# First products of chunk 1 in the prologue, rows turned one tile further ahead, two tiles' rows loaded first, a pair as last tile

### Which function is being tuned?

```python
h = onehot(x) @ W                                   # 4 x 1024 tokens, D = 192
# Mamba block
xn = layernorm(layernorm(h), ln_w, ln_b)
xin, res = split(xn @ in_proj_w.T)                  # 384 + 384
u = silu(causal_conv(xin, 4 taps) + conv_b)
dt, B, C = split(u @ x_proj_w.T, [48, 16, 16])
delta = softplus(dt @ dt_proj_w.T + dt_proj_b)
h_t = exp(delta_t * A) * h_(t-1) + delta_t * B_t * u_t    # 16 states
y = (sum_n C[n] * h[n] + u * D) * silu(res)
h = h + y @ out_proj_w.T
# mixture of 8 experts, the best 2 of each token
tokens = layernorm(h, gamma, beta)
probs = softmax(tokens @ router_w); topw, topi = top_k(probs, 2)
out = sum_e gate_e * (silu(tokens @ w1[e]) @ w2[e]) # 192 -> 768 -> 192
h = h + out
```

### What does the change do?

- Prologue: the two transposes of chunk 1 stand around the dt products; VectorE takes them out (to `xm_a`, `xm_b`) ahead of its first correction; IN0 and IN1 of chunk 1 follow at once; the gate rows 1 and 2 of chunk 0 go to `decay_ps` and are taken out by ScalarE. Convolution 0 of chunk 1 stands ahead of the broadcast for step 2, convolutions 1 and 2 in steps 0 and 1.
- Expert stage: `turn_rows(j + 2)` stands ahead of `first_product(j + 1)`, and on ScalarE `move(j + 2)` ahead of `silu(j + 1)`; the rows of tiles 0 and 1 are loaded before any weights; the single is the first of each block of four, so that the last tile is a pair.
- At the end of the last chunk, five spins stand ahead of the last sum; two spins ahead of the first turn are gone.

```diff
 def number_uses():
-    order += [(0, u) for u in ("RES0", "XP", "RES1", "RES2")]
+    order += [(0, u) for u in ("RES0", "XP")]
...
-        entry = ... (PAIRS + j // EVERY if j % EVERY == EVERY - 1 else j - j // EVERY)
+        entry = ... (PAIRS + j // EVERY if j % EVERY == 0 else j - j // EVERY - 1)
...
# SyncE
-            for j in range(4):
+            for j in range(2):
+                load_rows(j)
+            for j in range(2):
+                load_weights(j)
+            for j in range(2, 4):
                 load_rows(j)
                 load_weights(j)
...
# ScalarE
+            def first_gate_rows(m):
+                act.wait_ge(first_gates, m)
+                nc.scalar.activation(gres[:, 0, m, :], decay_ps[:, m - 1, :], ACT.Copy)\
+                    .then_inc(gates_taken, 1)
...
             last_part(0)
-            norm_out(1, 0)
-            norm_out(1, 1)
+            xin_out(1, 0)
+            xin_out(1, 1)
+            for m in (1, 2):
+                first_gate_rows(m)
...
             move(0)
             move(1)
+            silu(0)
+            post_norm_rows(NCH - 1)
             for j in range(NT):
-                silu(j)
-                if j == 0:
-                    post_norm_rows(NCH - 1)
...
                 if j + 2 < NT:
                     move(j + 2)
+                if j + 1 < NT:
+                    silu(j + 1)
...
# TensorE
+                    if not more and n == N - 1:
+                        pe.wait_ge(dbu_ready, NCH * N + 1)
+                        spin(5, ident[:, :])
...
-                    if not begun and n < MT:
-                        convolve(1, n)
+                    if not begun and n == 0:
+                        convolve(1, 1)
+                    if more and n == 1:
+                        convolve(c + 1, 2)
...
             project_x(0)
-            spin(1, ident[:, :])
+            turn(1, 0)
             pe.wait_ge(dt_ready, 1)
             for m in range(MT):
                 nc.tensor.matmul(y_ps[:, m, :], ...)   # dt
-            project_in(0, "RES1", MT + 1)
-            project_in(0, "RES2", MT + 2)
-            spin(4, ident[:, :])
+            turn(1, 1)
+            spin(1, ident[:, :])
+            project_in(1, "IN0", 0)
+            project_in(1, "IN1", 1)
+            for m in (1, 2):
+                nc.tensor.matmul(decay_ps[:, m - 1, :], w_in_a[...], xn_a[:, :], start=True, stop=False)
+                nc.tensor.matmul(decay_ps[:, m - 1, :], w_in_b[...], xn_b[:, :],
+                                 start=False, stop=True).then_inc(first_gates, 1)
             broadcast_b(0, 0)
-            for part in range(2):
-                turn(1, part)
-            project_in(1, "IN0", 0)
+            skip(0)
             broadcast_b(0, 1)
-            project_in(1, "IN1", 1)
-            skip(0)
+            project_in(1, "IN2", 2)
+            convolve(1, 0)
             broadcast_b(0, 2)
-            project_in(1, "IN2", 2)
...
-            spin(2, ident[:, :])
             turn_rows(0)
             project_out(NCH - 1, 0)
             turn_rows(1)
             project_out(NCH - 1, 1)
             first_product(0)
...
+                if j + 2 < NT:
+                    turn_rows(j + 2)
                 if j + 1 < NT:
                     first_product(j + 1)
                 if j == 1:
                     post_turn(NCH - 1, 1)
-                if j + 2 < NT:
-                    turn_rows(j + 2)
                 second_product(j)
...
# VectorE, ahead of first_correction(0); its own two gate copies are gone
+            for part, (what, dst, rows) in enumerate((("TA", xm_a, P), ("TB", xm_b, DH))):
+                k, uses = pre_use(1, what)
+                dve.wait_ge(filled[k], uses + 1)
+                nc.vector.tensor_scalar(dst[:, :], work[k][0:rows, :], ln_w[part], ln_b[part],
+                                        ALU.mult, ALU.add).then_inc(freed[k], 1)
```

More of the change, by code:

```diff
@@ L331, in mamba_moe @@
             first_normed = sem("first_normed")
+            first_gates = sem("first_gates")
+            gates_taken = sem("gates_taken")
             first_filled = sem("first_filled")
@@ L400, in mamba_moe @@
         EVERY = PAIRS // SINGLES + 1
-        entry = list(range(FIRST)) + [FIRST + (PAIRS + j // EVERY if j % EVERY == EVERY - 1 else j - j // EVERY)
+        entry = list(range(FIRST)) + [FIRST + (PAIRS + j // EVERY if j % EVERY == 0 else j - j // EVERY - 1)
                                       for j in range(REST)]
@@ L804, in scan_chunk @@
                 act.wait_ge(delta_ready, c + 1)
+                if c == 0:
+                    act.wait_ge(gates_taken, 2)
                 for n in range(N):
@@ L813, in scan_chunk @@
                                              scale=a_neg[:, m, n:n + 1]).then_inc(decay_ready, 1)
[L814 to L819, removed]
+                    if not begun and n == 0:
+                        xin_out(1, 2)
                     if not more and n == 3:
@@ L829, in scan_chunk @@
                     if more:
-                        if begun and n in (1, 2):
+                        if n in (1, 2):
                             conv_out(c + 1, n - 1)
@@ L955, in _ @@
                     add_residual(NCH - 1)
-                    post_norm_out(NCH - 1, 1)
                 if j == 2:
@@ L962, in _ @@
                     move(j + 2)
+                if j + 1 < NT:
+                    silu(j + 1)
+                if j == 1:
+                    post_norm_out(NCH - 1, 1)
         @block.tensor
@@ L1004, in project_in @@
                 k = claim(pre_use(c, u))
-                nc.tensor.matmul(work[k][:, :], w_in_a[:, m * P:(m + 1) * P], xn_a[:, :], start=True, stop=False)
-                nc.tensor.matmul(work[k][:, :], w_in_b[:, m * P:(m + 1) * P], xn_b[:, :], start=False, stop=True)\
+                x_a, x_b = (xm_a, xm_b) if c == 1 else (xn_a, xn_b)
+                nc.tensor.matmul(work[k][:, :], w_in_a[:, m * P:(m + 1) * P], x_a[:, :], start=True, stop=False)
+                nc.tensor.matmul(work[k][:, :], w_in_b[:, m * P:(m + 1) * P], x_b[:, :], start=False, stop=True)\
                     .then_inc(filled[k], 1)
@@ L1110, in scan_chunk @@
                         skip(c)
+                    if not more and n == N - 1:
+                        pe.wait_ge(dbu_ready, NCH * N + 1)
+                        spin(5, ident[:, :])
                     if n >= N - 2:
                         accumulate(c, n)
-                    if not begun and n < MT:
-                        convolve(1, n)
+                    if not begun and n == 0:
+                        convolve(1, 1)
+                    if more and n == 1:
+                        convolve(c + 1, 2)
                     if begun:
-                        if more and n == 1:
-                            convolve(c + 1, 2)
                         if n in (2, 3):
@@ L1124, in scan_chunk @@
                     if more:
-                        if n == 4:
+                        if n == (4 if begun else 3):
                             project_in(c + 1, "RES0", MT)
@@ L1169, in _ @@
                     .then_inc(first_filled, 1)
-            project_in(0, "RES1", MT + 1)
-            project_in(0, "RES2", MT + 2)
-            spin(4, ident[:, :])
+            turn(1, 1)
[3 more added lines that the diff above has]
+            for m in (1, 2):
+                nc.tensor.matmul(decay_ps[:, m - 1, :], w_in_a[:, (MT + m) * P:(MT + m + 1) * P], xn_a[:, :],
+                                 start=True, stop=False)
+                nc.tensor.matmul(decay_ps[:, m - 1, :], w_in_b[:, (MT + m) * P:(MT + m + 1) * P], xn_b[:, :],
+                                 start=False, stop=True).then_inc(first_gates, 1)
             broadcast_b(0, 0)
-            for part in range(2):
-                turn(1, part)
-            project_in(1, "IN0", 0)
+            skip(0)
             broadcast_b(0, 1)
-            project_in(1, "IN1", 1)
-            skip(0)
+            project_in(1, "IN2", 2)
+            convolve(1, 0)
             broadcast_b(0, 2)
-            project_in(1, "IN2", 2)
             for c in range(NCH):
@@ L1314, in first_correction @@
                                                ALU.max, ALU.subtract).then_inc(first_max, 1)
[L1316 to L1320, removed]
             def first_end(m):
@@ L1569, in _ @@
             norm_moments(2)
+            for part, (what, dst, rows) in enumerate((("TA", xm_a, P), ("TB", xm_b, DH))):
[3 more added lines that the diff above has]
+                                        ALU.mult, ALU.add).then_inc(freed[k], 1)
             first_correction(0)
             first_correction(1)
-            first_gate_rows(1)
             first_correction(2)
@@ L1576, in _ @@
             first_end(1)
-            first_gate_rows(2)
             first_end(2)
```

### What did one profiled run look like?

The page is one execution under the profiler, slowest core; times in us unless marked ns, Lnnn a source line. Parts: engine busy times, 40 slices in busy tenths (PEclk is TensorE's granted clock), DMA queues, the critical chain, the costliest instruction groups (busy, mean ns, idle before and its releaser), DMA issues.

```text
span 1223.4 us, 14218 instructions
## 1 busy us (share of the span) xinstructions
PE 1088.6 (89%) x4470; PEld 633.1 (52%) x4470; DVE 848.2 (69%) x1301; ACT 657.5 (54%) x1114; POOL 702.9 (57%) x347
## 2 busy tenths in 40 slices
PE   9898889889889899988988987868799999999995
PEld 3343334334345243433443433423599988888885
DVE  5577989999999989999999998999322111111101
ACT  3646736846856664784684584544254334434441
POOL 6654656757677766767766675766325333333333
PEclk9988889999989989998998997888899999999998
DMA  2111311231141132132114114111869778877882
GB/s 68 50 36 35 81 43 50 62 90 52 52 110 62 41 93 75 53 77 84 62 56 106 52 51 117 62 47 52 205 146 233 173 185 195 192 173 192 188 193 20
DMA packets 92684, 119.65 MB, mean 98 GB/s; under 512 B 9970, under 2 KB 81090, under 8 KB 92608
## 3 DMA queue, kind: packets, MB, share of 16 engines
q1 hardware_dynamic: 75616, 94.16, 26.7%
q0 software_dynamic: 16992, 24.58, 10.9%
HBM read 92.87 MB, written 17.95 MB: 91 GB/s over the span
## 4 chain that ended last, share of the span: by engine, by line
issue 36%; PE 34%; POOL 18%; DMA 5%; ACT 3%; DVE 3%; SPq 0%; POOLq 0%; DVEq 0%; ACTq 0%
POOL hc L591 12%; PE hp L1215 12%; PE yp L1232 10%; DMA du<-sp_one 4%; POOL lists L574 3%; PE work L1014 3%; PE tr L1193 2%; PE y_ps L1100 1%; PE b_bc L969 1%; DVE hst L1463 1%; POOL post_rstd L210 1%; PE work L1006 1%; ACT xp L928 1%; PE work L1005 1%; POOL bc_rows L536 1%
## 5 line engine op out<-in xcount | busy, mean ns | idle before, releaser
L591 POOL TENSOR_TENSOR hc<-hst,c_bc 128x1536 f32<-128x1536 f32 x128 | 441.7, 3451 | 239.9 <-DVE hst L1463 239.8
L1100 PE MATMUL y_ps<-hc,ident 128*128 128x512 f32 x768 | 393.1, 652 | 5.6 <-POOL hc L591 5.6
L1100 PEld LDWEIGHTS y_ps<-hc,ident 128*128 128x128 f32 x768 | 153.2, 207 | 193.8 <-issue 183.7
L812 ACT ACTIVATE decay_ps<-delta,a_neg 128x512 f32<-128x512 f32 x256 | 170.0, 683 | 112.9 <-DVE hst L1463 112.6
L1478 DVE TENSOR_TENSOR dbu<-du,b_bc 128x1536 f32<-128x1536 f32 x128 | 221.6, 1731 | 9.5 <-PE b_bc L1084 9.4
L626 POOL DMA_INDIRECT out<-ys,token x72 | 111.2, 1545 | 202.9 <-issue 76.9
L1698 DVE TENSOR_SCALAR ys<-yp,gate_c 128x192 f32<-128x192 f32 x72 | 27.1, 414 | 272.7 <-PE yp L1232 272.7
L928 ACT ACTIVATE xp<-tr,affine 64x256 f32<-64x256 f32 (+3 forms) x160 | 77.5, 535 | 196.4 <-PE tr L1193 195.9
L1215 PE MATMUL hp<-xp,w_sb 64*128 64x256 f32 (+1 forms) x1440 | 151.6, 361 | 9.6 <-ACT hid L945 9.6
L1463 DVE TENSOR_TENSOR_SCAN hst<-decay_ps,h_last,dbu 128x512 f32<-128x512 f32 x128 | 155.8, 1259 | 0.8 <-ACT decay_ps L812 0.8
L1463 DVE TENSOR_TENSOR_SCAN hst<-decay_ps,dbu 128x512 f32<-128x512 f32 x128 | 148.3, 1201 | 11.2 <-ACT decay_ps L812 11.2
(11 more groups left out here) (205 smaller groups left out, 1099.9 us busy)
## 6 DMA issues: line engine op xcount, KB each, us to landing
c_bc<-c_scratch SPq DMA_DIRECT2D x64, 512.0 KB, 3.7
w_sb<-w SPq DMA_DIRECT2D x40, 576.0 KB, 5.7
w_sb<-w SPq DMA_DIRECT2D x40, 288.0 KB, 4.1
w_sb<-w SPq DMA_DIRECT2D x40, 192.0 KB, 3.9
xt<-lists SPq DMA_DIRECT2D x32, 197.0 KB, 5.2
du<-sp_one POOLq DMA_DIRECT2D x7, 768.0 KB, 8.3
delta<-du POOLq DMA_DIRECT2D x7, 768.0 KB, 5.8
w_sb<-w SPq DMA_DIRECT2D x40, 96.0 KB, 4.5
```

What stands on the lines that cost most here:

```text
L591: nc.gpsimd.tensor_tensor(hc[:, n % HS, :, :], hst[:, n % 2, :, :], c_bc[:, (n // CG) % 2, n % CG:n % CG + 1, :].broadcast_to([P, MT, CH]) ...
L812: nc.scalar.activation(decay(n, m), delta[:, s, m, :], ACT.Exp, scale=a_neg[:, m, n:n + 1]).then_inc(decay_ready, 1)
L1100: mm = nc.tensor.matmul(y_ps[:, m, :], ident[:, :], hc[:, n % HS, m, :], start=False, stop=(n == N - 1))
```

### How long did it take before?

| what | value |
|---|---|
| median of three runs | 1224.73 us |
| the profiled execution's own time | 1225.16 us |
| its span | 1223.4 us |
| PE busy | 1088.6 us (89%) |
| DVE busy | 848.2 us (69%) |
| POOL busy | 702.9 us (57%) |
| ACT busy | 657.5 us (54%) |
| mean granted clock of TensorE | 0.943 |

### Faster or slower?

The changed kernel takes 1206.57 us, the median of four runs (1206.21 to 1210.59), against 1225.24 us before (four runs, 1221.74 to 1227.74). The profiled execution, the longest of the four, took 1210.59 us with a span of 1208.6 us, 14.8 us shorter than that of before.

The account below looks back on a forecast made before the run. TensorE, at full clock, was taken as the bound of the steady expert stage. First steps 5, expert-stage start 4 and steady stage 9.6 sum to 18.6 us off 1224.7, about 1206 us, between 1200 and 1213.

Parts of the forecast that it names:

- the first steps give 5 us, through the wait for the broadcast: First steps of the scan: the 3.87 us broadcast wait goes, plus about 1 to 2 us from two earlier steps; 5 us.
- the denser prologue holds the clock up: Prologue and first scan steps: denser TensorE work holds the clock up; counted within the 5 us, no size of its own.
- the start of the expert stage keeps about 4 us: Start of expert stage: rows issued first remove the second turn's 5.17 us wait; about 4 us kept, as other loads shift.
- the silu behind the move costs 1.37 us for each single, 9.6 us in all: Steady expert stage: with the move first, silu starts when its product is there; all seven 1.37 us gaps go, 9.6 us.
- the end counts nothing, since a pair hides the last wait: End of kernel: a last pair hides the 2.87 us indirect DMA wait but adds a 1.54 us DMA; nothing counted.
- The way to a slower kernel: Prologue clock falls, chain loses 10 us; late weights keep expert-stage gaps; some 1230 us, chance of slower 0.02.

### Why was the prediction right in its sum and wrong in its parts?

The forecast was 1206 us and the kernel took 1206.57, but two of its three terms were missed, in opposite directions, and they cancelled. That the two figures lie within 1 us is luck.

**Main cause.** The change takes 17.5 us off, of which about 11 come from the scans and 6 from the expert stage (the expert-stage part alone took 6.2 us off, ratio 0.9949). The 11 us of the scans (give or take some 4, from the two intervals) come from the place of chunk 1's convolutions, one step earlier on TensorE, and of the first two's outputs, two steps and one step earlier on ScalarE. With those put back (and with them one gate projection, from step 3 to step 4) and the new prologue kept, the kernel took 1216.90 us, no better by its ratio (0.9948) than without the new prologue. The outputs must not move ahead without the convolutions: with the convolutions alone put one step later and ScalarE's outputs left early, the kernel took 1223.75 us, ratio 0.9996. The other half, early convolutions with the outputs left late, was not run, so how the 11 us divide between the two engines stays open. ScalarE, which works in order, had, in the kernel before, stood 4.84 and 3.61 us at convolutions and then held the decays of step 5 behind two silus and two table loads, so that VectorE waited 6.62 us; now it waits 1.33 us. The new prologue has the inputs of two convolutions ready before the scans begin, so the 11 us belong to the prologue and the early place together; the early place without the prologue was not run.

**Step "the first steps give 5 us, through the wait for the broadcast": mis-sized, and its mechanism was the smaller half.** The wait of 3.87 us for the broadcast did go and the third product of du with B started 5.0 us earlier. VectorE's path to the first step was even, as said (57.01 instead of 57.19 us). But with the steps of chunk 0 put back on both engines and the new prologue kept, that lead (then 6.3 us) shrank to 2.3 us by step 9: ScalarE stood 5.54 us at the second convolution and 3.61 at the third. What lasts is what the prediction didn't price: the stall of 6.62 us behind silus and table loads, which stood in the trace of before at 96.26 us, after the stretch that the prediction looked at closely. The term measured 11.3 us (17.5 less 6.2, give or take some 4) instead of 5; the lead in the trace is 11.4 us at step 9 and 7.7 at the end of the scans. The Trainium skill, "Perfetto Trace Analysis", section "Tensor Engine Instruction (MATMUL, LD_WEIGHTS)", calls ScalarE, VectorE and GpSimd strictly first in, first out, and the trace agrees: the decays of step 5 needed no convolution, and started at 95.45 us, 0.12 us behind the end of the second table load.

**Step "the denser prologue holds the clock up": true only in the changed kernel as a whole.** The granted clock from 56 to 110 us was 0.78 before, 0.94 after, and 0.81 with the new prologue but the steps of chunk 0 as before. In that kernel the six skip products still ran at full clock (2.74 us), and the convolution at 66.89 us, behind 4.62 us without work and one broadcast, ran in part at the lower level (6.43 us instead of 3.60). So the new prologue alone did not keep the clock up beyond its own stretch. And there the stall of 6.62 us came back with the convolution ahead of it at the higher level, so the stall isn't the clock's.

**Step "the start of the expert stage keeps about 4 us": failed.** It gave 0.4 us (from the last product of du with B to the first gated output 44.8 us instead of 45.2). The prediction saw that tile 2's rows were now needed earlier, and priced this at about 1 us. It cost 4.54 us of wait, and the product behind it ran in part at the lower clock, 5.84 us instead of 4.16. Those rows are issued at 864.79 us behind eight weight loads and the turn starts at 872.56. With only the turn of tile 2 put back behind the first product of tile 1 the kernel took 1203.49 us, ratio 0.9823, and its trace was 3.6 us ahead at the fourth gated tile. With the order of the loads put back instead it took 1206.52 us, so of the two edits that met here the reordered loads were worth nothing measurable as long as the early turn stood.

**Step "the silu behind the move costs 1.37 us for each single, 9.6 us in all": right in its mechanism, 2.5 us too high in what arrives.** Blocks of four tiles take 31.2 us instead of 32.5, TensorE has no gap from 960 to 1160 us, and with the old order of turns, moves and silus in the changed kernel the 1.37 us came back at each single. Seven blocks at 1.27 us are 8.9 us. Against them stands one new wait: a turn that now comes earlier waited 0.94 us for its rows, which are issued behind eight stores of padding. From the first gated output to the last it is 311.9 us instead of 319.0, 7.1 less; the remaining 0.8 us were not traced.

**Step "the end counts nothing, since a pair hides the last wait": right in its size, wrong in its reason.** From the end of TensorE's last product to the end of the span it is 12.75 us instead of 12.38; the wait of 1.00 us before that product is the same and the one before the last DMAs is 2.80 us instead of 2.87, so this wait was not hidden, as the prediction had said it would be, but neither did the second DMA of 1.54 us lengthen the end by more than 0.4 us. In one other trace it did not come free: with the expert-stage part of the change alone the same stretch took 16.08 us, the last output DMAs standing one behind another. Why only there stays open.

**The way to a slower kernel** (the clock falling in the prologue, weights late in the expert stage) did not show: the gate products ran at 1.13 us a pair from 50.62 us, and the granted clock from 40 to 56 us was 1.00. No product of the changed kernel's expert stage shows a wait for weights.

### What carries over to other kernels?

When one engine runs in program order, the price of a late input is not the wait in front of its own line but that wait plus everything that stands between it and the next thing another engine needs: move the producer a step ahead, and move the consumer only as far as the producer allows, since here the consumer left early and the producer moved back by one step cost 17 us. When a wait is taken away at the start of a stage, look for the next transfer in the same queue that is needed: turns placed one tile further ahead and a move put ahead of the silu were worth 8.6 us in the steady state and cost 5.9 us at the start, of which putting back the first turn alone recovered 3.6 by the fourth tile. A forecast that is right in its sum should still be taken apart by term.

### What did the runs show of the hardware that was not expected?

The rows of a tile (197 KB) were used 3.4 us after their issue when nothing was ahead of them (854.76 to 858.12 us), and 7.8 us after it behind eight weight loads (864.79 to 872.56), in a stretch where the DMA share was 1.07:

```profile
862.00:876.00 14.00, 9.46 (x64) 7.74 (x65) 2.88 (x16) 7.44 (x15) 1.68 (x1) 0.81 1.07 276
```

One fall of the clock at the router's products costs the scans some 3 us. In chunk 6 of the changed kernel's profiled execution the router's products ran at 0.59 us a pair (0.39 in the kernel with the old load order), and VectorE waited for them:

```profile
727.78 0.59 PE L1067 MATMUL work<-router_a,xm_a 128*128 128x8 f32 x2
...
728.93 0.19 DVE L1382 TENSOR_REDUCE col<-work 128x4 f32<-128x32 f32 x1 [3.58 <-PE work L1067]
```

The scans' lead fell from 11.3 to 8.2 us there. In two kernels whose scans are the same program, with the old loop order and with the old load order in the expert stage, these products ran at 0.39 us a pair for the most part, VectorE waited 0.21 and 0.25 us, and the lead stayed at 11.7 and 12.3 us to the end. The same happens in chunk 1 of the changed kernel (the lead falls from 11.7 to 8.8 us) and, the other way, in chunk 3, where the kernel before has the slow products (437.37 us, 0.59) and the lead rises from 9.5 to 12.4. So executions differ from one another partly by the chunks that meet such a fall. Whether this made the profiled execution the longest of its four stays open: the kernel with tile 2's turn put back met both falls too, and its profiled execution (1203.84 us) was not the longest of its own.

A table load took 1.28 us and the next activation started within 0.02 us of its end (80.34, 81.64), with nothing idle ahead of it. The Trainium skill, "ScalarE: Activation LUTs", section "What ACT_TABLE_LOAD costs", gives 1283 ns for the load, which the trace confirms, and about 1380 ns of drain besides, 2.66 us for each switch. No such drain is seen at the two switches here, so the measured 1.28 us counts.
